# Gates and delta rule in one block, the first pair's keys, gate and queries moved ahead, attention's late split on other engines

## The edit

It puts the gates' block into the delta rule's block (its buffers lie in `hT`, which is unused so early), and changes the order of pair 0's work: the first tap of the keys on ScalarE stands within the gates' chain; the gate addition and its mask go from VectorE to GpSimd (with a copy out of PSUM on ScalarE), the exponential of the decays to step 4; z goes to A_ for pair 0, the first queries the bank B_[1], with their matmuls at step 5 and their taps at step 6. The mask products go behind the keys' taps. The ternary scales start at step 6, and the second pair's weights are loaded at the block's start. In attention the late split goes to ScalarE (high part) and GpSimd (low part).

```diff
@@ attention, POOL, ahead of the weight pieces
+for i in range(2):
+    pool.wait_ge(late_hi, i + 1)
+    nc.gpsimd.tensor_tensor(qk_lo[:, i, 1, :], qk[:, i, 1, :], qk_hi[:, i, 1, :].bitcast(F32), ALU.subtract).then_inc(late_split, 1)
@@ attention, ACT, s == FIRST, behind the two late_out activations
+for part in range(2):
+    act.wait_ge(late_out, part + 1)
+    nc.scalar.copy(qk_hi[:, part, 1, :], qk[:, part, 1, :]).then_inc(late_hi, 1)
@@ attention, DVE (split(c) did the copy and the subtraction; split(0) stays, written out)
-                    if s == REST + 1:
-                        split(1)
@@ attention, PE
-pe.wait_ge(split_done, 2 * (u // (UNITS // DC)) + 2)
+pe.wait_ge(split_done, 2) if u == 0 else pe.wait_ge(late_split, 2)
@@ the gates' block goes; its streams stand at the head of the delta rule's
-        with ExitStack() as tmp:
-            pre = Stage(nc, tmp, sems, "gp")
...
+        xT = early(P, (DC, W))
...
@@ delta rule, SP: at the head
+sp.wait_ge(wlo_done, WPARTS // 2)
+sp.dma_start(wh[:, :, :, :].rearrange("p c e n -> p c (e n)"), Wq4[:, :, 8 * DK:16 * DK]).then_inc(w_in, 16)
@@ delta rule, POOL
+pool.wait_ge(mstep, 3)          # ahead of the memsets
...
 prepare(f)
 if f == 0:
+    pool.wait_ge(gact, 5)
+    exponents(0)                # + maskc, + G, in place of VectorE
+    pool.wait_ge(mstep, 7)
     key_scales(0)
@@ delta rule, ACT: gates' stream
+nc.scalar.activation(t1[:, :, :], t1[:, :, :], ACT.Ln, bias=1.0).then_inc(gact, 1)
+keys_first(0, 0)
 act.wait_ge(gdve, 2)
 ... Exp of kr and of egl
+keys_first(0, 1)
 ... the tables
+act.wait_ge(gsel_mm, 1)
+for e in E2:
+    nc.scalar.copy(gb[e][0][:, :, :], chunks(B_[0], e)).then_inc(gact, 1)
@@ ACT front
-if n == 0:
+if n == 0 and f > 0:
     keys_first(f, 0)
     keys_first(f, 1)
-    if f == 0:
-        decays(0, 0)
-        decays(0, 1)
...
+if n == 4 and f == 0:
+    decays(0, 0)
+    decays(0, 1)
+    gate_out(0, 1)
...
-if n == 8:
+if n == (8 if f > 0 else 5):
     queries_first(f, 0)
@@ DVE front_late
+if n == 2 and f == 0:
+    level_masks()
...
+if n == 6 and f == 0:
+    for s in range(1, CONVK):
+        queries_tap(0, 0, s)
+    for i in SCALES_AT[0]:
+        ternary_scale(i)
@@ DVE, ahead of the pairs: to POOL
-for e in E2:
-    dve.wait_ge(gsel_mm, 1)
-    nc.vector.tensor_tensor(gb[e][0][:, :, :], chunks(B_[0], e), wide(maskc), ALU.add).then_inc(gbl_done[e], 1)
-for e in E2:
-    dve.wait_ge(gbl_done[e], 1)
-    nc.vector.tensor_tensor(gb[e][0][:, :, :], gb[e][0][:, :, :], spread(G_, 0, e)[:, :, 0:CK], ALU.add).then_inc(gbm_done[e], 1)
@@ DVE levels
-if l == 2:
+if l == 2 and f > 0:
     queries_tap(f, 0, s)
...
-for n in range(SCALES * (l - 1) // (LEVELS - 1), SCALES * l // (LEVELS - 1)):
+for n in SCALES_AT[l]:          # (0, 1), (2,), (3, 4), (5, 6), (7,), (8, 9)
     ternary_scale(n)
@@ PE: z into A_ and queries into B_[1] for pair 0; key_gram no longer waits for z there
-last = nc.tensor.matmul(F1[i][...]
+last = nc.tensor.matmul((F1 if f > 0 else A_)[i][...]
...
-project(F1[e], e, 0, k, qp_mm[e])
+project(queries_bank(f, e), e, 0, k, qp_mm[e])   # B_[1] for (0, 0)
@@ PE level 1
+if l == 1 and f == 0:
+    pe.wait_ge(gact, 5 + 2)
+    pe.wait_ge(q_conv[0], 1)
...
+if l == 1 and f == 0:
+    pe.wait_ge(z_silu[e], 1)
```

More of the change, by code:

```diff
@@ L483, in _ @@
                 other_rows(0)
[L485 to L496, removed]
+                for i in range(2):
+                    dve.wait_ge(misc_free[i], use(i, "proj", i, 0) + 1)
+                    nc.vector.tensor_copy(qk_hi[:, i, 0, :], qk[:, i, 0, :]).then_inc(hi_done, 1)
+                    dve.wait_ge(hi_done, i + 1)
+                    nc.vector.tensor_tensor(qk_lo[:, i, 0, :], qk[:, i, 0, :], qk_hi[:, i, 0, :].bitcast(F32), ALU.subtract).then_inc(split_done, 1)
                 for i in range(1, RKZ):
@@ L631, in select_next @@
                         if u % (UNITS // DC) == 0:
-                            pe.wait_ge(split_done, 2 * (u // (UNITS // DC)) + 2)
+                            if u == 0:
+                                pe.wait_ge(split_done, 2)
+                            else:
+                                pe.wait_ge(late_split, 2)
                         select(i, u)
@@ L1365, in delta_rule, with early @@
         hT = sb("hT", [P, H, W])
+        free = [0]
+        def early(rows, shape, dt=F32):
+            n = 1
+            for size in shape:
+                n *= size
+            ap = flat(hT[0:rows, :, :])[:, free[0]:free[0] + n].bitcast(dt)
+            free[0] += n
+            return ap.rearrange("p (a b) -> p a b", b=shape[1]) if len(shape) == 2 else ap
+        xT = early(P, (DC, W))
+        jj, ii = K["jj"], K["ii"]
+        jx, later = early(P, (CK,), I32), early(P, (CK,), I32)
+        m1, m2U, m2L = (early(P, (LEVELS, CK), I32) for _ in range(3))
+        ba = early(P, (NT, 2 * H))
+        t0, t1, t2 = (early(P, (NT, H)) for _ in range(3))
+        gr, kr = early(GR, (HALF, P)), early(GR, (HALF, P))
         stats, mv, rstd = sb("stats", [P, TPS, 6]), sb("mv", [P, TPS, 2]), sb("rstd", [P, TPS])
@@ L1406, in delta_rule @@
         tern_pieces += [(rawp[:, r:r + 1, i:i + PIECE], rsp[:, r:r + 1]) for r in range(DC) for i in range(0, HIDDEN, PIECE)]
+        SCALES_AT = (0, 1), (2,), (3, 4), (5, 6), (7,), (8, 9)
         TERN_OVER = (1, 2)
@@ L1494, in triangle_scaled, with queries_bank @@
             return engine.tensor_tensor(NTb[e][:, :, :], NTm[e][:, :, :], cols(cneg[f % 2][:, e, :])[:, :, 0:CK], ALU.mult)
+        def queries_bank(f, e):
+            return B_[1] if (f, e) == (0, 0) else F1[e]
         def ends_seq(q):
@@ L1503, in _ @@
             def _(sp):
+                sp.wait_ge(wlo_done, WPARTS // 2)
+                sp.dma_start(wh[:, :, :, :].rearrange("p c e n -> p c (e n)"), Wq4[:, :, 8 * DK:16 * DK]).then_inc(w_in, 16)
+                sp.wait_ge(gdve, 1)
+                sp.dma_start(gates.rearrange("(a r) n -> r a n", r=GR), gs[:, :, :]).then_inc(gates_out, 16)
+                sp.wait_ge(gact, 4)
+                sp.dma_start(glast.rearrange("(a r) n -> r a n", r=GR), egl[:, :, :],
+                             allow_slow_non_contiguous=True).then_inc(gates_out, 16)
                 def gates_in(f):
@@ L1509, in gates_in, with weights_in @@
                             sp.dma_start(gb[e][f % 2][rows(c), :, :], src[:, rows(c)].partition_broadcast(CK)).then_inc(gb_in[e][f % 2], 16)
+                def weights_in(f):
+                    h = head(f, 0)
+                    ge(sp, whi_done, WPARTS * (f - 1))
+                    sp.wait_ge(wlo_done, WPARTS // 2 + WPARTS * (f - 1))
+                    sp.dma_start(wh[:, :, :, :].rearrange("p c e n -> p c (e n)"), Wq4[:, :, h * 4 * DK:(h + 2) * 4 * DK]).then_inc(w_in, 16)
                 sp.wait_ge(gates_out, 2 * 16)
@@ L1526, in _ @@
             def _(pool):
+                for e in E2:
+                    weights_low(1, e)
                 mh8 = mhalf[:, :].rearrange("p (e t) -> p e t", e=2)
@@ L1531, in exponents @@
                     for e in E2:
-                        pool.wait_ge(gb_in[e][f % 2], CPT * 16 * ((f + 1) // 2))
+                        if f == 0:
+                            pool.wait_ge(gact, 5 + e + 1)
+                        else:
+                            pool.wait_ge(gb_in[e][f % 2], CPT * 16 * ((f + 1) // 2))
                         nc.gpsimd.tensor_tensor(gb[e][f % 2][:, :, :], gb[e][f % 2][:, :, :], wide(maskc), ALU.add).then_inc(gbl_done[e], 1)
@@ L1679, in queries_first @@
                     ge(act, q_silu[e], f)
-                    first_tap(YQ[e], F1[e], Q_, f, e, q0_done[e])
+                    first_tap(YQ[e], queries_bank(f, e), Q_, f, e, q0_done[e])
                 def gate_out(f, i):
@@ L1739, in front @@
                         keys_out(f, 1)
-                        gate_out(f, 1)
+                        if f > 0:
+                            gate_out(f, 1)
                         keys_to_state(f, 0)
@@ L1747, in front @@
                         values_first(f, 1)
-                    if n == 8:
+                    if n == (8 if f > 0 else 5):
                         queries_first(f, 0)
+                act.wait_ge(gxt_mm, 1)
+                nc.scalar.copy(xT[:, 0, :], bk[0][0][:, :]).then_inc(gxt_act, 1)
+                act.wait_ge(gxt_act, 1)
+                act.wait_ge(gxt_dve, 1)
+                for c in range(DC):
+                    nc.scalar.copy(xhi[:, c, :], xT[:, c, :]).then_inc(gxt_act, 1)
+                nc.scalar.activation(nega_row[:, :], alog_row[:, :], ACT.Exp).then_inc(gxt_act, 1)
+                act.wait_ge(gchain, 3)
+                nc.scalar.activation(t1[:, :, :], t1[:, :, :], ACT.Exp).then_inc(gact, 1)
+                act.wait_ge(gact, 1)
+                nc.scalar.activation(t1[:, :, :], t1[:, :, :], ACT.Ln, bias=1.0).then_inc(gact, 1)
+                keys_first(0, 0)
+                act.wait_ge(gdve, 2)
+                nc.scalar.activation(kr[:, :, :], kr[:, :, :], ACT.Exp).then_inc(gact, 1)
```

(142 more changed lines are left out.)

160 lines of the change are left out of this document (5 added, 155 removed).

## What the kernel has to compute

```python
x = layernorm(x + attention(x))          # 16 heads of 16, power-law decay mask
x = layernorm(x + fp4_ffn(x))
x = layernorm(x + delta_attention(x))    # the second stretch of the change
x = layernorm(x + ternary_ffn(x))

# delta_attention: 8 heads of 128, chunks of 64 tokens
q, k, v, z = split(x @ W_qkvz)
b, a = split(x @ W_ba)
q, k, v = silu(causal_conv4(q)), silu(causal_conv4(k)), silu(causal_conv4(v))
beta, g = sigmoid(b), -exp(A_log) * softplus(a + dt_bias)
g = cumsum(g, within a chunk)
decay = tril(exp(g_i - g_j))
T = inverse(I + strict_tril((beta * k) @ k.T * decay))
# then, over the chunks in sequence:
v_n = T @ (beta * v) - T @ (beta * k * exp(g)) @ S
out = (q * exp(g)) @ S + tril(q @ k.T * decay) @ v_n
S = S * exp(g_last) + (k * exp(g_last - g)).T @ v_n
y = (norm_weight * rmsnorm(out) * silu(z)) @ W_out
```

## Where the time went without the edit

| | before |
|---|---|
| time, median of 3 runs | 465.88 us (461.92 to 466.0) |
| the profiled execution: time / span of the slowest core | 462.42 us / 460.3 us |
| spans of the 8 cores | 454.4 to 460.3 us |
| granted TensorE clock, core 6 | 0.907 |
| busy PE / PEld | 400.1 us (87%) / 324.9 us (71%) |
| busy DVE | 338.1 us (73%) |
| busy ACT / POOL | 212.1 us (46%) / 131.1 us (28%) |

### Its profile

The page is one execution under the profiler, slowest core; times in us unless marked ns, Lnnn a source line. Parts: engine busy times, 40 slices in busy tenths (PEclk is TensorE's granted clock), DMA queues, the critical chain, the costliest instruction groups (busy, mean ns, idle before and its releaser), DMA issues. The chain is left out here.

```text
span 460.3 us, 10660 instructions; the slowest of 8 cores (454.4 to 460.3 us)
## 1 busy us (share of the span) xinstructions
PE 400.1 (87%) x4140; PEld 324.9 (71%) x4140; DVE 338.1 (73%) x821; ACT 212.1 (46%) x507; POOL 131.1 (28%) x211
## 2 busy tenths in 40 slices
PE   6987999895998868798999999999998999987881
PEld 4666677663456556688997898779986997865471
DVE  8688697857998747656778977999599973444455
ACT  4553656563132136422566467554854343333350
POOL 7011311342001234432255555346323120012001
PEclk9997999998899856766599999999999999977897
DMA  6700000002730000400030003000000000000001
GB/s 166 227 2 1 1 0 1 1 1 88 171 126 1 1 1 2 118 1 3 7 111 1 4 4 115 2 2 5 1 1 2 4 3 1 1 1 0 0 2 46
DMA packets 17585, 14.12 MB, mean 31 GB/s; under 512 B 9296, under 2 KB 15744, under 8 KB 17536
## 3 DMA queue, kind: packets, MB, share of 16 engines
q1 hardware_dynamic: 16992, 13.45, 10.0%
q10 hardware_dynamic: 544, 0.00, 0.1%
HBM read 12.91 MB, written 0.54 MB: 29 GB/s over the span
## 5 line engine op out<-in xcount | busy, mean ns | idle before, releaser
L1843 DVE SCALAR_TENSOR_TENSOR gd_YK<-gd_bk,dc_cw,gd_YK 128x511 f32<-128x511 f32 (+2 forms) x48 | 35.3, 744 | 0.8
L512 DVE TENSOR_REDUCE at_nm<-at_psN 128x1 fp32r<-128x512 f32 (+2 forms) x48 | 23.0, 508 | 10.4 <-PE at_psN L582 9.8
L1777 ACT COPY gd_ZS<-gd_bk 128x128 f32<-128x128 f32 x40 | 10.7, 267 | 37.3 <-PE gd_bk L2356 37.3
L1760 ACT COPY gd_O<-gd_bk 64x128 f32<-64x128 f32 x56 | 13.5, 259 | 31.1 <-PE gd_bk L2316 31.0
L1168 POOL TENSOR_TENSOR dc_wlo<-dc_wh,dc_whi 128x512 fp32r<-128x512 f32 x14 | 18.4, 1336 | 26.6 <-ACT dc_whi L1165 24.8
L2356 PE MATMUL gd_bk<-gd_L,gd_NTb 64*64 64x32 f32 x640 | 24.6, 231 | 1.3 <-DVE gd_L L1898 1.3
L2050 DVE SCALAR_TENSOR_TENSOR gd_V<-gd_bk,gd_cneg,gd_VV 64x128 f32<-64x128 f32 x56 | 17.2, 347 | 10.8 <-PE gd_bk L2316 10.4
L2356 PEld LDWEIGHTS gd_bk<-gd_L,gd_NTb 64*64 64x64 f32 x640 | 22.7, 148 | 3.4 <-issue 1.8
L2385 PE MATMUL gd_bk<-gd_U,gd_ZS 64*64 64x32 f32 x640 | 24.5, 230 | 0.0
L2331 PE MATMUL gd_bk<-gd_V,gd_KK 128*128 128x128 f32 x112 | 20.1, 302 | 4.5 <-DVE gd_V L2050 3.7
L577 PE MATMUL at_psN<-at_KZ,at_QT 128*128 128x128 f32 (+2 forms) x64 | 18.9, 370 | 5.0 <-DVE at_nm L512 4.8
(11 more groups left out here) (422 smaller groups left out, 1193.4 us busy)
## 6 DMA issues: line engine op xcount, KB each, us to landing
dc_wh<-in_L_attn_W_qkvz SPq DMA_DIRECT2D x4, 1024.0 KB, 8.7
dc_wout<-in_L_attn_W_out SPq DMA_DIRECT2D x1, 1024.0 KB, 12.4
prep<-in_L_ffn_w_fc SPq DMA_DIRECT2D x1, 1024.0 KB, 9.9
prep<-in_L_ffn_w_proj SPq DMA_DIRECT2D x1, 1024.0 KB, 10.7
gd_gb<-gates SPq DMA_DIRECT2D x12, 64.0 KB, 6.7
prep<-in_L_ffn_w_down SPq DMA_DIRECT2D x1, 704.0 KB, 8.8
prep<-in_L_ffn_w_gate SPq DMA_DIRECT2D x1, 640.0 KB, 8.0
prep<-in_L_ffn_w_up SPq DMA_DIRECT2D x1, 640.0 KB, 8.8
```

Of the source, the lines that this page charges most:

```text
L512: done = nc.vector.tensor_reduce(out[:, k, a:a + 1], ps[:, c:c + (k + 1) * P], AX.X, ALU.max)
L1843: nc.vector.scalar_tensor_tensor(out[:, s:W], bank_[:, 0:W - s], cw[:, j, head(f, e), CONVK - 1 - s:CONVK - s], out[:, s:W], ALU.mult, ALU ...
```

## Timing with the edit

New time over old: 0.9951, so close to no change.

The changed kernel takes 462.05 us (median of 20 runs) against 463.88 us for the kernel before (20 runs). The ratio is 0.9951, with a 95% interval of 0.9932 to 0.997: about 2.3 us faster. The forecast was 459 us, a gain of 7. (Ratios and counts of cores leave out executions in which the cores of one die took over 1% longer than those of the other at a lower clock, or whose time is over 1.5% above the kernel's fastest.)

A forecast was written before the change was run, and what follows sets the result against it. The vector engine and handoffs between engines, not total work, were taken to set the pace in two stretches. Gains 3 + 1 + 2.5 + 1 = 7.5 us, kept as 7, took 465.9 to 459 us; 8 in 10 between 454 and 464.5.

The forecast's parts named there:

- the delta rule's: Delta rule: inverse's start 1 us, queries' matmuls ahead of the inverse 2.5 us, their taps off VectorE's path 1 us.
- Attention: Late split of queries and keys moves from VectorE to ScalarE and GpSimd; TensorE's 2.89 us idle time goes: about 3 us.
- The inverse's start: Delta rule, before pair 0's inverse: keys' taps start some 3.9 us earlier, little reaches the inverse: 1 us gained.
- The queries' matmuls out of the chain: Between first join and level 1's product: first queries' matmuls, 2.86 us, go ahead of the inverse into TensorE's gaps: 2.5 us.
- their taps out of VectorE's path: Inverse, level 2: the first queries' taps leave VectorE's path between joins: 1 us gained.
- The sum: Whole kernel: 3 + 1 + 2.5 + 1 = 7.5 us, kept as 7 for changed clocks and waits downstream.
- The counter-case: Decays, masks, VectorE queue delay first join 4 us; GpSimd's subtractions delay attention's weight work: 467 us; no separate chance given.

## Review

### Why the prediction was wrong

The measured change is 462.05 against 463.88 us, ratio 0.9951, about 2.3 us; I had forecast a gain of about 7 us, 3 in attention and 4.5 in the delta rule less a little. That the forecast time of 459 us is only 3 us off is luck: it was counted from 465.9 us, the median of the first three runs, 2 us above that of all 20. The step that failed is the delta rule's: its part alone took 464.73 us against 464.27, where 4.5 us were forecast, and of the 6.3 us that attention's part brings alone (457.47 us) it takes back about 4. On the core that counts it costs as much as it brings or more, by two things. It puts the first join of pair 0's inverse 2.7 us farther behind the FP4 block. And it takes the first head's six matmuls of 512 columns (of twelve for the queries) away from behind that join, after which TensorE goes through the inverse at 1.2 GHz on about half of the cores. The time of a kernel with both put right was not measured: with the moved taps and sums put behind the first joins it was 458.73 us, with the first head's queries put back in their old place 462.4 us.

**Attention.** I gave 3 us for taking the split of the late queries and keys off VectorE, from TensorE's wait of 2.89 us behind it. The mechanism was right, and so was its size in attention. The wait went, and with it the half clock behind it (0.59 in the 6 us from 36, full afterwards); attention ends 2.4 us earlier in the changed kernel, 3.0 us earlier with this part alone. For the kernel's time it was undersized: alone it brought 6.3 us, and 6.2 us on the median core. Where the other 3 us come from stays open, as only one execution of each kernel was profiled, and that of the kernel before was a fast one (median core 456.5 us, 459.5 over 17 others). In it the slowest core got full clock back only at 204.3 us, behind the second head's queries, and took 39.4 us for the inverse where the other seven took 36.5 to 36.7; whether more cores do so in the usual execution, no trace shows.

**The inverse's start.** I had it 1 us earlier, since the keys' taps could start 3.9 us earlier and the moved work would fill a wait. That has the wrong sign: it came 2.7 us later. The keys' taps did begin 4 us earlier. I saw that the queries' taps and two ternary sums, 3.7 us, would fill a wait of 1.76 us, and that the decays' exponential would stand behind table reloads, and still left a gain of 1 us. I had summed the waits as if they could overlap. They stand one behind another in VectorE's order: 1.53 us for the decays, 2.04 us for the values' first tap, 2.30 and 1.40 us of moved work, and only then the second triangle. ScalarE loaded a table for 1.28 us in front of the decays and again in front of z. The Trainium skill says in "ScalarE: Activation LUTs", section "What ACT_TABLE_LOAD costs", that a table load takes about 1283 ns; this trace agrees with 1.28 us each. Putting the taps and sums behind the joins brought the first join from 32.6 to 28.5 us behind the FP4 block and the kernel to 458.73 us. Against the kernel before (29.9) that is 1.4 us earlier: the gain of 1 us was there to be had, and VectorE's order took it.

**The queries' matmuls out of the chain, 2.5 us, and their taps out of VectorE's path, 1 us.** The matmuls' own cost was read rightly: level 1's first product follows the first join by 1.8 us in place of 4.2 on most cores. What I put at next to nothing was the clock afterwards. On three of eight cores it came back early, and they need about 31 us from first join to first state update in place of 36.5; that is more than the 3.5 us forecast, but partly by luck, as they also spent 10 to 13 us of it at half clock in place of 20.5. On the other five the step failed outright: 38.1 to 40.6 us, 32 to 36 of them at half clock. I had read the 2.86 us of the queries' matmuls as pure cost. In the kernel before they began at half clock, and on seven of eight cores full clock was back within 1 us of their end. With six matmuls whose results nobody reads put at that place in the changed kernel, the share of cores ending above 456 us fell from 50 of 96 to 5 of 48 (from 64 of 128 to 11 of 72 with four and three more executions counted in). The kernel's time did not follow (462.66 us), since one such core in eight is enough. Filling TensorE's idle time ahead of the joins with 14 such matmuls instead changed nothing in the time (461.77 us).

On core 4 of the changed kernel TensorE stood idle for 4.45 us, in which the clock fell to 1.2 GHz, and then kept 0.50 from 200.2 to 225 us: 24.8 us with 414 matmuls, mostly of 32 columns, in which the profile shows it busy throughout. On core 3, idle for 5.00 us, 2.4 GHz was back by 201. "TensorE: Matmul & The Clock Gate" of the Trainium skill says, in its part on the HAM clock gate, that the throttled state is the default and that activity releases it. Core 3 agrees with that; the 24.8 us of core 4 do not, and there the measurement decides.

**The sum.** I added gains as if every core had them, and took "changed clocks downstream" as half a microsecond. Nearly half of the cores did gain that much (41 of 96 ended at 446.6 to 452 us, where of 272 cores of the kernel before, in the runs beside the other kernels, one did), but the time is that of the slowest of eight, and that core got only attention's gain minus the losses.

**The counter-case** was that decays, masks and the longer VectorE queue hold up the first join by 4 us and GpSimd's subtractions delay attention. The first half named the right mechanism; it measured 2.7 us. The second did not show: attention ended earlier. It had no word on the clock in the inverse.

What stays open: which cores lose the clock in a given execution. In one kernel both kinds occur, the same core changes from execution to execution, and neither the idle time ahead nor the moment of the first join sorts them in these traces.

### What to carry to other kernels

When matmuls move out of a stretch of small ones to ahead of it, look at the granted clock of that stretch on every core; a 3 us block of large matmuls in a chain may be earning more than it costs, as it did here on most cores. Before filling an engine's wait with moved work, write down that engine's queue from the wait to the next thing others depend on, with each item's own releaser (a late DMA behind a semaphore counts too), and add up the waits and durations, which here stood one behind another. On a multi-core metric, look at the spread over cores: a change that splits the cores into a fast and a slow group is worth what the slow group shows.

### What the runs showed of the hardware

A kernel that did 6 more matmuls of 512 columns in TensorE's critical chain, about 3 us, had six of eight cores finish pair 0's inverse in 31.0 to 31.8 us (the others 35.1 and 43.1), against 38.1 to 40.6 us on five of eight cores without them (the other three 30.0 to 31.6). Busy time did not tell the cores apart: TensorE was busy for 8.00 of 8 us with 144 matmuls on one core and with 245 on another of the same execution. The clock also fell where TensorE had no longer idle time than 1.35 us in the 10 us before, on core 2 of the kernel with 14 matmuls in the gap, and stayed at 0.50 for 30.7 us. And the removal of a 2.9 us stop in attention took with it a stretch at 0.59 of the clock; attention ended 3.0 us earlier.
